# VectorE's order around the first expert choice, and a product without a reader in the later router chunks

**Trace summary.** How to read it: one execution, slowest core, us unless ns; L and a number is a source line. 1 busy time by engine, 2 the same in 40 slices (tenths; PEclk the granted TensorE clock), 3 DMA queues, 4 the chain that set the end, 5 groups by cost and what they waited for, 6 DMA issues and landing times.

```text
span 383.7 us, 6327 instructions
## 1 busy us (share of the span) xinstructions
PE 347.7 (91%) x2091; PEld 287.7 (75%) x2091; DVE 270.0 (70%) x823; ACT 153.3 (40%) x341; POOL 165.7 (43%) x184
## 2 busy tenths in 40 slices
PE   5998878989999999999989999997899797999991
PEld 5995566987788788878679999987799446955440
DVE  4858999525647657576678778675757964578996
ACT  2214079742333343333655447745656412510000
POOL 5850143035667755754137702002185860037750
PEclk9999998559999999999999999999999988999997
DMA  7951169463344443550011110110011119833352
GB/s 197 274 172 31 33 247 424 152 146 82 85 91 113 111 105 83 127 102 2 2 32 39 41 40 1 40 40 0 2 42 37 41 50 289 278 105 82 95 143 79
DMA packets 29692, 38.90 MB, mean 101 GB/s; under 512 B 4566, under 2 KB 25143, under 8 KB 29404
## 3 DMA queue, kind: packets, MB, share of 16 engines
q1 hardware_dynamic: 25292, 32.05, 30.4%
q0 software_dynamic: 1536, 3.15, 2.8%
q10 hardware_dynamic: 2832, 3.29, 2.5%
HBM read 22.72 MB, written 12.73 MB: 92 GB/s over the span
## 4 chain that ended last, share of the span: by engine, by line
PE 61%; DVE 13%; ACT 6%; POOL 5%; issue 4%; DMA 2%; ACTq 0%; SPq 0%; DVEq 0%; POOLq 0%
PE ps L979 9%; PE ps L2069 7%; PE ps L2025 6%; PE ps L951 5%; PE ps L952 5%; PE ps L953 5%; POOL slots L1368 4%; PE ps L2177 3%; PE ps L1993 2%; PE ps L791 2%; PE ps L2005 2%; ACT xn L738 2%; PE ps L2189 1%; DVE xe_all L430 1%; DVE mx L1455 1%
## 5 line engine op out<-in xcount | busy, mean ns | idle before, releaser
L903 POOL TENSOR_TENSOR xe_all<-wide,wstage 128x384 f32<-128x384 f32 x48 | 48.5, 1013 | 54.9 <-ACT wstage L1067 45.4
L1067 ACT ACTIVATE wstage<-ps 128x384 f32<-128x384 f32 (+1 forms) x60 | 29.2, 489 | 68.0 <-PE ps L953 64.6
L2025 PE MATMUL ps<-V,wide 128*128 128x129 f32 x400 | 51.8, 276 | 0.0
L1110 DVE TENSOR_TENSOR xe_all<-ps,xe_all 128x384 f32<-128x384 f32 x48 | 26.6, 555 | 35.5 <-POOL xe_all L903 32.0
L951 PE MATMUL ps<-wide,gu_w 128*128 128x384 f32 x108 | 47.8, 442 | 1.7 <-DVE xe_all L1106 1.4
L979 PE MATMUL ps<-xe_all,wd 128*128 128x384 f32 x120 | 48.4, 486 | 0.0
L2025 PEld LDWEIGHTS ps<-V,wide 128*128 128x128 f32 x400 | 48.3, 191 | 0.1
L163 POOL TENSOR_TENSOR rstd<-sm,neg_half 128x9 f32<-128x9 f32 x10 | 18.0, 1804 | 66.2 <-DVE sm L157 50.0
L2069 PE MATMUL ps<-ew,xTd 128*128 128x512 f32 x96 | 45.2, 617 | 0.5 <-DVE R L1485 0.5
L952 PE MATMUL ps<-wide,gu_w 128*128 128x384 f32 x108 | 37.6, 349 | 0.0
L953 PE MATMUL ps<-wide,gu_w 128*128 128x384 f32 x108 | 37.6, 348 | 0.0
(11 more groups left out here) (273 smaller groups left out, 771.0 us busy)
## 6 DMA issues: line engine op xcount, KB each, us to landing
wide<-combine_w SPq DMA_DIRECT2D x22, 384.0 KB, 5.6
slots<-xe_all SPq DMA_DIRECT2D x7, 768.0 KB, 13.5
xe_all<-slots SPq DMA_DIRECT2D x16, 192.0 KB, 3.8
slots<-wide ACTq DMA_DIRECT2D x16, 192.0 KB, 3.0
xall<-in_x SPq DMA_DIRECT2D x8, 288.0 KB, 6.0
out<-R SPq DMA_DIRECT2D x8, 192.0 KB, 2.2
Q<-sQK SPq DMA_DIRECT2D x8, 144.0 KB, 2.3
K<-sQK SPq DMA_DIRECT2D x8, 144.0 KB, 2.5
```

Source lines behind the costliest of these rows:

```text
L903: nc.gpsimd.tensor_tensor(t4[v % 2], cB[c % 2][:, of_expert(u), :], s4[u % 2], ALU.mult).then_inc(t_ok, 1)
L1067: nc.scalar.activation(s4[u % 2][:r], bank[u % 2][:r, :CH], ACT.Silu).then_inc(s_ok, 1)
L1110: nc.vector.tensor_tensor(h4[u % 3], bank[2 + pair(u) % 2][:, :CH], t4[pair(u) % 2], ALU.mult).then_inc(h_ok, 1)
L2025: last = nc.tensor.matmul(bank[6 + k // 3][:, k % 3 * (C + 1):(k % 3 + 1) * (C + 1)], PT[n % 2][:, jk, i0:i0 + P], V[n % 2][:, jk, :], sta ...
```

**Timings so far.**

| what | value |
|---|---|
| median of 3 runs | 386.74 us (385.29 to 386.83) |
| the profiled execution | 385.51 us, its span 383.7 us |
| TensorE busy | 347.7 us (91%) |
| VectorE, ScalarE, GpSimd busy | 270.0, 153.3, 165.7 us |
| chain that ended last | TensorE 61%, VectorE 13%, ScalarE 6%, GpSimd 5% |
| mean granted clock of TensorE | 0.957 |

**Task.**

```python
x = x + conv0(ln_c(x))                      # token mixer over the batch's rows
t = x.reshape(8, 576, 128)
n = ln_t(t)
probs  = softmax(n @ router)                # 8 experts
combine = top-2 of probs, other entries 0
gate = silu(einsum('nd,edh->enh', n, W_gate)); up = einsum('nd,edh->enh', n, W_up)
y = einsum('enh,ehd->end', gate * up, W_down)
t = t + shared(n) + einsum('ne,end->nd', combine, y)
x = x + gamma * attention(ln_c(t))          # second block
out = x + switch_moe(ln_t(x))               # 16 experts with a capacity
```

**Patch.** VectorE's part: the low halves of chunks 3 to 8 are put between the statistics and between the rounds of the first choice, where those of chunks 3 and 4 followed the second round, that of chunk 5 followed the fourth, and those of 6 to 8 followed the weights. TensorE's part: in chunks 5 to 11 of the router, one float32 product of the identity with 256 columns of constants is written to bank 1, which nothing reads, after the 12 residual additions are done.

```diff
@@ front_vector
             residual3(dve, 11)
+            low_halves3(dve, 3)
             stats3(dve, f, 10)
             stats3(dve, f, 11)
+            low_halves3(dve, 4)
             keep_logits(dve, 0)
             dve.wait_ge(lg3, 1)
             d = Steps(dve, dve3b)
             choose(d, 0, 0)
+            low_halves3(dve, 5)
             choose(d, 0, 1)
-            low_halves3(dve, 3)
-            low_halves3(dve, 4)
+            low_halves3(dve, 6)
             choose(d, 0, 2)
+            low_halves3(dve, 7)
             choose(d, 0, 3)
-            low_halves3(dve, 5)
+            low_halves3(dve, 8)
             weigh(d, 0)
-            for n in range(6, CHUNKS):
+            for n in range(9, CHUNKS):
                 low_halves3(dve, n)
@@ front_tensor
                 if n < 4:
                     out(n + 8)
+                if n >= 5:
+                    pe.wait_ge(tok_ok, CHUNKS)
+                    nc.tensor.matmul(bank[1][:, :256], ident, konst[:, :256], start=True, stop=True)
             logits3(pe, CHUNKS - 1)
```

**Predicted.** ScalarE sets the router's pace, about 1.9 us a chunk, with TensorE the limit at 0.50 and bounding the expert stage. Gains of 0.34, 0.9 and some 1.8 us, together 3.0, gave 383.8 us, range 382.2 to 387.5.

**Effect.** Slower: a run takes 0.93% more time than it did.

The changed kernel takes 389.59 us as the median of 22 runs (386.38 to 392.70), the kernel before 385.40 us over its 22 runs (383.26 to 389.25). The ratio is 1.0093, with a 95% interval of 1.0071 to 1.0115: the change makes the kernel slower by 0.9%, about 3.6 us. The ratio is formed from the fast executions alone, so it isn't the quotient of the two medians, which lie 4.2 us apart. Of this, 4.5 us are there by the first transposes back of the expert stage (99.76 us against 95.25); the rest comes later, and what sets it is not shown.

A forecast was written before the change was run, and what follows sets the result against it.

The forecast's parts named there:

- that the clock would hold: Router chunks with added products: TensorE's clock expected to stay full, each product about 0.43 us, off the path within 1.9 us.
- The other side: Router: clock falls all the same, six or seven products at 0.85 us, less 0.8; 391 us, 4.5 slower; slower chance 0.16.
- the removed wait: Router: TensorE's 0.77 us wait for VectorE's low half, removed by the new order; 0.8 us in the slow case.
- The 0.34 us: End of the router: ScalarE's wait at chunk 11, counted as a gain of 0.34 us.
- the 0.9 us of the earlier logits: End of the router: the last logits, ending 1.58 us behind ScalarE's last copy before, would come 0.9 us sooner.
- The half-speed expert products: Expert stage from 80.18 us: 4.3 us of products at half speed, gain at most 2.15, some 1.8 us counted.
- That the gain is kept to the end: From the expert stage on: the 3.0 us gained would be kept because TensorE bounds the expert stage.
- at 0.50 TensorE itself becomes the limit: Router before the change: at half clock TensorE works without a gap after its 0.77 us wait, ending the logits at 76.08 us.
- the first choice's weights: Router, VectorE's new order: weights about 1.8 us later, near 71 us, still about when TensorE reaches them.

**Why the prediction was wrong.**

It forecast 383.8 us, faster, within 382.2 to 387.5 us. The kernel became slower, 389.59 us.

**The main cause.** In the router chunks TensorE's granted clock falls to 0.50 at about 64 us with or without the added products, and at that clock each of them holds TensorE for 1.00 us where TensorE has next to no idle time: a chunk without a product takes it 1.81 us there, and ScalarE brings one about every 1.9 us. The chunks now come every 2.77 us, the logits end at 81.0 instead of 76.1 us, and from the transposes of chunk 4 (the last chunk without a product) to the first transposes back of the expert stage it takes 40.07 us instead of 36.01. With the products only from chunk 7 on, all behind the fall, the same stretch takes 40.09 us and the kernel 390.29 us; with them only in chunks 5 and 6 it takes 36.00 us and the kernel 385.08 us.

The expert products start 21.20 us after chunk 4's transposes instead of 16.69, 4.51 us later. The first two products cost nothing: one ran at full clock, and the other took the place of a 0.77 us wait for VectorE, so that the transposes of chunk 7 start 5.98 us after those of chunk 4, before 6.02. The five behind them cost 4.55 us, 0.91 us each. Of the 4.51 us, 0.45 us are made up in the expert stage, where the clock is full again 3.4 us after TensorE's first wait for VectorE there, and not 4.3.

**The step that failed: that the clock would hold.** The prediction took a stretch from 48 to 52 us, where the clock stayed full with TensorE busy 1.84 of 4 us, and concluded that a chunk with a 0.43 us product in it would keep it too. In the changed kernel TensorE was busy 1.74 of 2 us from 62 to 64 us, and the clock fell to 0.50 within the next us. So the busy share of one stretch did not carry over to another with other work: from 48 to 52 us it was projections, from 62 to 64 us transposes, eight-column logits and one product. Why the clock fell there stays open. The Trainium skill says in "TensorE: Matmul & The Clock Gate", section "Part 4: PE-mode transpose", that a transpose does not count as a busy TensorE in the way a matmul does for the clock. The kept stretch without transposes and the lost one with them are in line with that, but from 54 to 62 us the clock stayed at 1.00 with transposes in every chunk (and projections beside them only up to 60 us), and no run here tests the transposes by themselves.

**The other side was seen, and given too little.** The prediction named this very case as the strongest way to the other side, with the clock falling all the same, six or seven products on the path, 0.8 us gained from the removed wait for VectorE, and 391 us. The mechanism was right, and so nearly was the size: 0.85 us a product was estimated from 512-column passes and 1.00 us was measured (at full clock 0.43 and 0.51). Six products ran at half clock, and the first of them filled the place of the removed wait, so that 4.55 us were lost up to the first expert product. What it left out is the 0.45 us made up behind that. Slower by over 0.5% had a chance of 0.16.

**The 0.34 us and the 0.9 us of the earlier logits.** The prediction counted 0.34 us for a wait of ScalarE at the last chunk that a full clock would remove, and 0.9 us for last logits that would follow ScalarE's last copy sooner. Most of this did not come even where the clock held, though with larger products than forecast. With 512-column products and the clock at 1.00 throughout, TensorE resumed after its first wait for VectorE in the expert stage 20.58 us after chunk 4's transposes, before 20.94: 0.36 us sooner, not 1.24. ScalarE still waited 0.22 us at the last chunk. Its last copy ended at 74.65 us, but the last chunk's product stood in TensorE's queue ahead of the last logits until 75.25 us. A 256-column product, 0.43 us shorter at full clock (0.94 against 0.51 us), would have left less of that; no run shows it at full clock to the end.

**The half-speed expert products.** Before, the first expert products behind that wait ran 4.3 us at half clock, and the prediction counted 1.8 us for a full clock there. This term was right in size: in the 512-column execution that kept the clock, the stretch to the first transposes back of the expert stage is 2.36 us shorter than before, and 2.00 us of that come behind that wait.

**That the gain is kept to the end, because TensorE bounds the expert stage.** It was kept only as far as that stage. The kernel with 512 columns ends the stage's last down product at 185.32 us, before 187.08, but in its profiled execution the clock is at 0.83 from 260 to 270 us and at 0.77 and 0.55 from 315 to 325 us:

```profile
260.00:270.00 10.00, 8.76 (x67) 8.46 (x66) 6.14 (x17) 5.59 (x13) 0.49 (x2) 0.83 0.00 0
...
315.00:320.00 5.00, 1.73 (x8) 1.27 (x9) 2.07 (x10) 0.98 (x2) 0.00 (x0) 0.77 0.70 217
320.00:325.00 5.00, 5.00 (x27) 5.00 (x26) 1.11 (x2) 1.20 (x3) 0.00 (x0) 0.55 0.97 330
```

The kernel before had 1.00, 1.00 and 0.66 in these stretches, and 0.66 from 305 to 310 us. The attention products ended 0.66 us earlier than before, the last products of the second block's experts 0.96 us later, and the kernel took the same time, 1.0001 of before over its seven executions with a high clock. One profile doesn't show that this is the rule; what sets these later falls stays open.

**The new order on VectorE.** The prediction counted 0.8 us from the removed wait in its slow case. With the order alone the kernel took 385.74 us, a ratio of 1.0021 (0.9994 to 1.0048), and the expert products started 16.70 us after chunk 4's transposes, before 16.69. Chunks 7 to 10 were paced by ScalarE, about 1.9 us a chunk, where TensorE at half clock needs 1.81 us. So the prediction's step that at 0.50 TensorE itself becomes the limit did not hold for the pace of these chunks, and the wait was made up without the new order. In the changed kernel the first choice's weights came 2.20 us later than before, counted from chunk 4's transposes (forecast 1.8), and cost nothing at this place: they were ready at 71.8 us, and TensorE took them up at 74.6 us.

**What to carry to other kernels.**

Work that is put on TensorE only to keep its clock is to be priced at the low clock: take the stretch as it is at 0.50 and ask whether TensorE has idle time there. Here it had about 0.1 us a chunk, and 0.91 of the 1.00 us of each such product behind the fall was paid. Whether the clock holds is to be seen over many executions and not in one trace. Such a product is better not put in the queue ahead of the last product that others wait for. And a wait on the chain is worth something only if the engine that sets the pace would use the time: the 0.77 us wait for VectorE was on the chain that ended last, yet ScalarE's pace took its place once it was gone.

**What the runs showed of the hardware that was not expected.**

- In the changed kernel the granted clock fell with TensorE busy 0.94 and 0.80 of 1 us in the two stretches before it, and with no wait longer than 0.20 us behind a product. In the profiled executions it fell at about 62.3 to 65.5 us in six kernels with quite different work in chunks 5 and 6, and at 69.8 us in the one with a product in chunk 4 as well.
- One kernel has both outcomes: with 512-column products seven executions had a mean clock of 0.979 to 0.981, three one of 0.938 to 0.945, and the three took 11 to 17 us longer. The Trainium skill says in "TensorE: Matmul & The Clock Gate", section "What's actually happening", that TensorE's clock has only two levels and that the moment at which it rises after the start varies between runs of one kernel. The stretches at 0.50 and 1.00 agree with the two levels, and the other values are those of stretches in which the clock changed; whether a fall comes at all, as in the seven and three executions, is a different variation, which these executions show by themselves.
- A float32 product of 256 columns took 0.51 us at full clock and 1.00 us at half. The Trainium skill gives four passes for it in "FP8 and Floating Point Precision", section "TensorE Precision Notes"; the estimate from that, 4 x 256 columns at 2.4 and 1.2 GHz, is 0.43 and 0.85 us, and the figures measured here lie 0.08 and 0.15 us above it.
- In the profiled execution with 512-column products the clock did not fall in the gap of 2.44 us in the expert stage, though TensorE was busy only 2.65 of the 5 us from 75 to 80 us there, while it fell in busier stretches, at 62.3 to 65.5 us, in six kernels.
